# Fractal stage: the store of x1 and the load of the next x, taken row tile by row tile

### Which function is being tuned?

```python
x = x + _L0_conv_ref(_gn(x), ...)     # layer 0: x1, the stage of the change
x = x + _L1_conv_ref(_gn(x), ...)
x = x + _L2_conv_ref(_gn(x), ...)
x = x + _L3_conv_ref(_gn(x), ...)
# layer 0, on the group-normed sample
x = (x - mn) / (mx - mn + EPS_K)                      # over the whole sample
measures = stack([box_sum(x, r) for r in (2, 4, 8, 16)])
log_measures = log(measures + EPS_K)
alphas = slope of log_measures over log(r)
out = (alphas - moving_mean) / sqrt(moving_var + BN_EPS) * gamma + beta
```

### What was edited?

Before, `finish` waits until the last unit of the sample is put back, issues both stores, and then, tile by tile, waits for the store and issues the load. Now each tile has its own turn: it waits until the tile's last unit is put back (unit 14 for tile 0, unit 15 for tile 1), issues its store, waits for that store and issues the load of that tile. The number, size and direction of the transfers are as before.

```diff
             def finish(s, following):
-                after(sp, sem["x_back"], U(s, UN))
                 for t in range(T):
+                    after(sp, sem["x_back"], U(s, UN - T + t + 1))
                     r0 = t * (H // 2)
                     sp.dma_start(d["x1"][s.e, r0:r0 + H // 2], X[ONCE[t], s.par, t])\
                       .then_inc(x1_stored[t], 16)
-                if following is not None:
-                    for t in range(T):
+                    if following is not None:
                         after(sp, x1_stored[t], s.e * 16 + 16)
                         load(following, t)
                 after(sp, sem["modes_out"], s.e + 2)
```

### What did one profiled run look like?

The page is one execution under the profiler, slowest core; times in us unless marked ns, Lnnn a source line. Parts: engine busy times, 40 slices in busy tenths (PEclk is TensorE's granted clock), DMA queues, the critical chain, the costliest instruction groups (busy, mean ns, idle before and its releaser), DMA issues. The chain is left out here.

```text
span 7970.4 us, 108046 instructions
## 1 busy us (share of the span) xinstructions
PE 6708.9 (84%) x35680; PEld 4239.3 (53%) x35680; DVE 5427.4 (68%) x10777; ACT 3991.1 (50%) x5926; POOL 334.4 (4%) x274
## 2 busy tenths in 40 slices
PE   5888888887888888849999979999999999636998
PEld 2444445444444445537777755565666666523443
DVE  7888888888888888755666665555555555366665
ACT  4777787777777777832222213434343434201211
POOL 0000000000000000001000000000000000000101
PEclk9899999888888898979999989999999999668999
DMA  1111111111111111156566667767676766399999
GB/s 79 71 71 70 71 66 42 48 59 71 71 71 71 71 71 71 34 160 207 194 198 206 209 219 177 179 165 178 163 182 164 180 166 170 108 331 282 319 330 306
DMA packets 793681, 1176.73 MB, mean 148 GB/s; under 512 B 201842, under 2 KB 683618, under 8 KB 780226
## 3 DMA queue, kind: packets, MB, share of 16 engines
q1 hardware_dynamic: 640450, 916.81, 38.0%
q10 hardware_dynamic: 133120, 140.54, 6.7%
q0 software_dynamic: 19712, 114.31, 3.6%
HBM read 706.59 MB, written 464.91 MB: 147 GB/s over the span
## 5 line engine op out<-in xcount | busy, mean ns | idle before, releaser
L451 PE MATMUL a_PS<-a_H,a_band 128*128 128x448 f32 x5120 | 2196.3, 586 | 354.4 <-DVE a_H L556 227.7
L451 PEld LDWEIGHTS a_PS<-a_H,a_band 128*128 128x128 f32 x5120 | 1026.4, 206 | 1374.1 <-issue 1095.8
L1263 PE MATMUL d_PS<-d_N,d_Bd 128*128 128x504 f32 x3072 | 1376.2, 600 | 80.2 <-ACT d_R L1370 56.8
L365 ACT ACTIVATE a_L<-a_PS,a_eps 128x896 f32<-128x896 f32 x1024 | 1024.8, 1001 | 444.6 <-PE a_PS L451 443.7
L1263 PEld LDWEIGHTS d_PS<-d_N,d_Bd 128*128 128x128 f32 x3072 | 577.5, 194 | 735.4 <-issue 731.8
L1446 DVE TENSOR_TENSOR d_X<-d_R,d_X 128x504 f32<-128x504 f32 x512 | 347.9, 679 | 878.0 <-ACT d_R L1370 878.0
L374 ACT ACTIVATE a_X<-a_L,a_alp 128x224 f32<-128x224 f32 x1024 | 816.4, 798 | 5.9 <-DVE a_L L565 5.9
L563 DVE TENSOR_TENSOR a_L<-a_L 128x1792 f32<-128x1792 f32 x256 | 517.6, 2022 | 361.4 <-ACT a_L L365 361.2
L1370 ACT ACTIVATE d_R<-d_PS,d_b 128x504 f32<-128x504 f32 x512 | 347.3, 681 | 781.9 <-PE d_PS L1263 673.2
L1121 DVE SCALAR_TENSOR_TENSOR c_XO<-c_PS,c_XC 128x128 f32<-128x128 f32 x1792 | 471.2, 409 | 317.8 <-PE c_PS L993 317.8
L1574 DVE TENSOR_TENSOR e_OUT<-e_PS,e_X 112x224 f32<-112x224 f32 x1024 | 430.4, 538 | 262.4 <-PE e_PS L1528 172.8
(11 more groups left out here) (188 smaller groups left out, 7604.4 us busy)
## 6 DMA issues: line engine op xcount, KB each, us to landing
d_X<-tmp_x SPq DMA_DIRECT2D x512, 252.0 KB, 5.0
a_X<-in_x SPq DMA_DIRECT2D x32, 3584.0 KB, 18.7
c_XC<-tmp_x SPq DMA_DIRECT2D x224, 512.0 KB, 4.5
tmp_x<-d_X SPq DMA_DIRECT2D x512, 204.8 KB
tmp_x<-a_X SPq DMA_DIRECT2D x32, 3136.0 KB, 18.9
tmp_x<-c_XO SPq DMA_DIRECT2D x128, 784.0 KB, 6.8
d_XR<-tmp_x ACTq DMA_DIRECT2D x256, 392.0 KB, 5.6
e_X<-tmp_x SPq DMA_DIRECT2D x128, 784.0 KB, 15.5
```

Of the source, the lines that this page charges most:

```text
L365: act.activation(out, PS[:, b0:b0 + 2, 0:2 * W], ACT.Ln, bias=eps[:, 0:1]).then_inc(sem["ln_done"], 1)
L451: last = pe.matmul(PS[:, 2 * (j % 2) + k, 0:2 * W], band[:, pos, :], Hb[:, u % 2, level, y1:y1 + HALF, :].rearrange("p y c -> p (y c)"), s ...
L1263: last = pe.matmul(PS[:, c % 2, 0:NW], Bd[:, c * 3 + s, :], N2[:, c % 4, :, s:s + NY], start=(s == 0), stop=(s == 2))
```

### What were the times without the change?

| What | Value |
|---|---|
| Measured time, median of 3 | 7988.46 us (7974.54 to 7988.79) |
| Span of the profiled execution | 7970.4 us |
| TensorE busy | 6708.9 us (84%) |
| VectorE busy | 5427.4 us (68%) |
| ScalarE busy | 3991.1 us (50%) |
| Store tmp_x<-a_X, x32 | 3136.0 KB each, median 18.9 us from issue to landing |
| Load a_X<-in_x, x32 | 3584.0 KB each, median 18.7 us from issue to landing |
| First and last issue of the store | 305.1 and 3455.8 us |

### Faster or slower?

Faster: a run takes 1.7% less time than it did.

The changed kernel takes 7842.05 us (7840.61 to 7847.68) against 7983.99 us of the kernel before in the same comparison: 142 us less, a ratio of 0.9826 with a 95% interval of 0.9812 to 0.984. The forecast was 7858 us, between 7835 and 7888.

A forecast was written before the change was run, and what follows sets the result against it. The prediction took the stage to be bound for a moment by a transfer, VectorE waiting for tile 0's load. 131 plus 7 less some 8 us gave 130 us saved: 7858 us, between 7835 and 7888.

The forecast's parts named there:

- That the wait is on the path: Fractal stage hand-overs: VectorE, busy 13.26 of 13.5 us directly afterwards, sets the pace, so its wait moves everything behind it.
- How the transfers share the engines: Hand-over: tile 0's load shares engines with tile 1's store, takes 19.3 us, lands near 1393, some 3 us to spare.
- The store by itself: Hand-over: tile 0's store alone, 3136 KB at 340 GB/s, should take 10 to 11 us instead of 13.9.
- the early start of tile 0's store: Hand-over: store moves from 1373.9 us to unit 14's put-back at 1362.4, so tile 0's load issues 14 us earlier.
- The end of the stage: Fractal stage's end: only one store instead of two is left after the last put-back, some 7 us gained.
- The 8 us taken off for waits that remain or return: Fractal stage: some 8 us deducted from the gain for waits that remain or return at TensorE or ScalarE.
- 131, 7 and -8 us: Fractal stage: 131 us of VectorE's load waits in 14 hand-overs, 7 at the end, less some 8; sum 130 us.

### Why the forecast held, and where its steps were off

**The main cause.** In every hand-over from one sample to the next, VectorE stood still until the row tile that it needs next had been loaded into the buffer that was just being stored. That wait was 135.7 us in the profile before, 135.0 of it in the 14 hand-overs, and is 0.8 us after, none of it in a hand-over; the time fell by 142 us. When the wait was taken away in another way, by loading 8 of 128 rows with the stores left where they were, the kernel took 7838.66 us, as good as the changed kernel's 7842.05. When it was made longer, by loading the other tile first, the waits grew by 146.9 us and the fractal stage by 140.3. The sign and the stage follow from this wait, and so does the size but for some us that come and go elsewhere (below).

**That the wait is on the path: right.** The forecast argued that VectorE is busy almost without a gap in the units behind the wait, so that what it waits there moves everything. The measured share is 0.93 on the way down (128.9 us of the stage, less 2.9 us that are gained at its end, for 134.9 us of wait) and 0.96 on the way up (140.3 for 146.9).

**How the transfers share the engines: the step that failed.** The forecast let tile 0's load take 19.3 us, as before, because it would share the DMA engines with tile 1's store, and so had it land only 3 us ahead of VectorE. It took 13.1 us and landed 11.7 us ahead. What matters is which of the two is issued first: the load was issued 0.55 us ahead of the store, took 13.1 us, and the store took 20.3. With the stores early but both issued ahead of the loads it was the other way round: 11.2 us for tile 1's store, 20.7 us for the load behind it. Here are the profiler's times from issue to landing, first for the load and the store of the changed kernel, then for the store and the load of the other:

```profile
DMA to landing us min/median/max: 13.1/13.1/13.1
DMA to landing us min/median/max: 20.3/20.3/20.3
```

```profile
DMA to landing us min/median/max: 11.2/11.2/11.2
DMA to landing us min/median/max: 20.7/20.7/20.7
```

In both the first has almost its time alone (11.7 us for a store by itself, 11.0 us for a load by itself), and the second takes the rest. It isn't a matter of direction: of two stores issued together, in the kernel before, the first took 13.8 us and the second 23.1, and of two loads issued together, in the kernel with the longer wait, 11.5 and 19.4 us. The Trainium skill says in "DMA: Bandwidth & Descriptors", section "Queues, rings and completion order", that "on each SDMA engine descriptors are consumed in ring order" (the SDMA engines are the DMA engines of the profile). These pairs, each issued on the one SyncE queue, agree with it. The error did no harm, as a tile that lands 3 us or 11.7 us early gives the same time. The store by itself took 11.7 us where the forecast had 10 to 11; 3136 KB at the 340 GB/s that it named are some 9.4 us.

**What follows from that step.** The forecast put the gain down to the early start of tile 0's store. That suffices: with it alone the kernel took 7842.49 us. But so does the alternation, which the forecast had not priced by itself: with both stores waiting for the last unit and then going tile by tile, the kernel took 7851.25 us, for the store alone needs 11.6 us instead of the 13.8 beside the other, and the load ahead of the other store 12.5 instead of 19.3.

**The end of the stage: over-sized.** The forecast took 7 us for the last sample, where only one store would be left after the last put-back. The last put-backs come close together, so the first store starts only some 2.6 us ahead of the second:

```profile
3325.80 0.93 ACT L381 ACTIVATE a_X<-a_X 128x896 f32<-128x896 f32 x1
3326.76 3.01 SPq L286 DMA_DIRECT2D tmp_x<-a_X  x2
3328.47 0.95 ACT L381 ACTIVATE a_X<-a_X 128x896 f32<-128x896 f32 x1
...
3351.81 0.38 SPq L731 DMA_DIRECT2D b_R<-in_R  x1
```

Before the change, the same place read:

```profile
3454.47 0.95 ACT L382 ACTIVATE a_X<-a_X 128x896 f32<-128x896 f32 x1
...
3480.69 0.38 SPq L732 DMA_DIRECT2D b_R<-in_R  x1
```

From the end of the last put-back (3328.47 + 0.95 = 3329.4) to the first load of the next stage are 22.4 us; before, they were 25.3 (3455.4 to 3480.69). The term is 2.9 us.

**The 8 us taken off for waits that remain or return: too small.** No wait for the load remained beyond the 0.8 us at the start. What returned is 13.2 us of VectorE waiting for the logarithms, for which the forecast named no cause. They come up in unit 3, where TensorE, in the hand-over shown in the last section, runs at its lower clock. The ledger of the stage is 134.9 us of wait and 2.9 us of VectorE's work less, and 13.2 us of waits more, that is 124.6; with 2.9 us at the stage's end it is 127.5 of the measured 128.9 us.

**How close the sum came: in part luck.** The forecast's 131, 7 and -8 us came out as 134.9, 2.9 and -13.2 us, with 2.9 us of VectorE's work, which the forecast had not named, and 1.9 us that the ledger doesn't explain. The errors cancel to within 1 us of the profiles' 129.4.

**The rest up to 142 us.** The forecast said 130 us less than 7988 us; the spans of the profiles differ by 129.4 us, the medians by 142. The kernel before was between 7962.87 and 7988.79 us in all its runs, and its median moved from 7983.99 to 7978.04 us from one comparison to the next. The surplus is of the size of that spread, and its cause is open.

### What carries over to other kernels?

A buffer that is stored and refilled has a chain of put-back, store, load and first use. Set the landing of the piece that is needed first against the moment at which its user comes. In these runs only lateness cost time, and two ways to cure it didn't add up. Where transfers go through one queue, as here, what the needed one stands behind decided when it landed (13.1 us ahead of the other, 19.3 and 20.7 us behind one), so issue the piece needed first ahead of other traffic, and begin each piece's store when that piece is done and not when all are.

### What did the runs show of the hardware that was not expected?

In unit 3 of the hand-over shown, TensorE's clock falls in the changed kernel where it did not before, after a pause of the same length. Here is TensorE's timeline at that place, before and then after:

```profile
1372.15 11.67 PE L451 MATMUL a_PS<-a_H,a_band 128*128 128x448 f32 x30
1386.87 4.03 PE L451 MATMUL a_PS<-a_H,a_band 128*128 128x448 f32 x10 [3.06 <-ACT a_L L365]
```

```profile
1324.80 10.87 PE L450 MATMUL a_PS<-a_H,a_band 128*128 128x448 f32 x28
1338.72 7.05 PE L450 MATMUL a_PS<-a_H,a_band 128*128 128x448 f32 x10 [3.05 <-ACT a_L L364]
```

And the stretches over the pause and the matmuls behind it, before and then after (length, then the busy time of PE, PEld, DVE, ACT and POOL, the granted clock, the DMA share and GB/s):

```profile
1382.00:1386.00 4.00, 1.82 (x5) 0.57 (x3) 3.65 (x8) 4.00 (x9) 0.00 (x0) 1.00 0.99 330
1386.00:1390.00 4.00, 3.13 (x9) 1.64 (x10) 3.42 (x3) 3.67 (x5) 0.00 (x0) 1.00 0.99 344
```

```profile
1334.90:1338.90 4.00, 0.95 (x4) 0.23 (x3) 3.59 (x9) 4.00 (x7) 0.00 (x0) 0.89 0.93 323
1338.90:1342.90 4.00, 4.00 (x6) 1.95 (x7) 2.43 (x3) 2.03 (x3) 0.00 (x0) 0.50 0.98 401
```

The pause is 3.06 us before and 3.05 us after. Before, the clock stays at 1.00 (2.4 GHz) and the ten matmuls take 4.03 us; after, it is 0.50 (1.2 GHz) and they take 7.05 us. These 3.0 us come back as VectorE's longer wait for the logarithms, 5.45 us instead of 2.49. Before the change, this hand-over had its low clock (0.50) from 1406 to 1418 us, behind TensorE's pause during the wait for the load; VectorE did not wait for TensorE there.

One hand-over is not the rule, though. In the kernel before, too, the waits for the logarithms just ahead of the next sample's statistics are 2.49 us in some hand-overs and up to 5.48 us in others. Over all 14 hand-overs they sum to 55.0 us before and 72.1 us after, 17.1 us more; elsewhere in the stage these waits shrank by some 4 us. With the early stores alone they sum to 67.6 us, with the alternation alone to 62.4 us, with the loads cut to 8 rows to 52.8 us, and with the longer wait for the load to 49.2 us. As the kernel with the short loads shows, taking the wait away doesn't by itself make them longer. Why the clock falls after one of two equal pauses and not after the other, no run here tells; it wasn't tried.
